# Graph-network layer on one core: group bases from one row of node numbers, and four groups ahead of the branch

## The chip, the cores and the metric

The kernel runs on one core of a Trainium2 chip. The metric is device time in microseconds (us) of one launch. The kernel before takes 200.3 us, the median of 3 runs (200.11 to 200.97).

## What is computed

A graph network updates 6250 nodes. Each of 106,250 edges (sorted by destination node) carries 96 floats; they are averaged per destination. Node features, that average and one graph row go through two linear layers with batch normalisation and ReLU between them; the sum with the node features is layer-normalised.

```python
sums = segment_sum(edge_attr, dst, num_segments=6250)
cnt = segment_sum(ones, dst, num_segments=6250)
h = concat([x, sums / maximum(cnt, 1), u[0]]) @ W1 + b1
h = relu((h - mean(h, 0)) * rsqrt(var(h, 0) + 1e-5) * gamma + beta)
out = layernorm(x + h @ W2 + b2)
```

## The kernel before

**Groups.** The edges are cut into 208 groups of 512 (128 partitions with 4 slots each). A group's destinations lie in a stretch of 40 nodes that starts at the group's base, its lowest node. DVE makes a one-hot table of 40 columns per slot (`one_hot` for one group, L822; `one_hots` for a batch of up to four, L830) by comparing `low_nodes` (0 to 39, in PSUM) with `dloc`, the destination less the base (`local_dst`, L812). TensorE (PE) sums the edges by 16 matmul records a group (`group`, L609), and DVE adds the 40 columns to `acc` at the base (`add_group`, L953). Seventeen groups are a step; step b fills about 512 nodes. In what follows group b.j is group j of step b, and add b.j its add.

**Transfers.** A step's edges come in four parts (5, 4, 4 and 4 groups, L307) into a ring that holds one step; a part of the next step is issued on SP's queue when PE has done the same part of this step (L333). SP's queue at the start: `D` (all destinations, 104 partitions by two rows of 512, L299), `low` (L300), the columns `dcols` of the first 21 groups, part 0, the rest of `dcols` (L320), parts 1 to 3 and `x_blk` (L323). ACT issues the weights (L456 to L464) when `D` has landed (L453). `xT_end` and `x_last` (L326, L327), which the end of the kernel reads, go out after step 0.

**Start.** DVE takes the smallest and the largest of each row of `D` (L807, L808): `base` and `most`. PE spreads the bases over the partitions by two matmuls with the identity (L594) between two sets of warm-up matmuls (L577). A group is bad if its base is below a bound, if it spans 40 nodes or more, or if its base is 6250 or more (L836 to L846); PE sums the bad ones (L600) and DVE writes `flag` (L859), on which every engine branches: to the path described here, or to a general one for other destinations. Two groups (`EARLY`) run on PE ahead of the branch. `base_row` (L855, L860) holds the bases as whole numbers that DVE loads as addresses of its adds. Meanwhile POOL clears `acc` (L398) and sets `cnt_rows` (L399).

**Steps.** A PSUM bank holds one group's sums (five banks, `BANKS`), so PE waits for an earlier add before it reuses one; group 0.4 needs add 0.0. `MAKE_FIRST` says after which add of step 0 DVE makes which batch of one-hots. In step 0 DVE also centres the weights after adds 8 to 10 (L887 on, needs the weights), and PE takes the vectors (L624, L631) among the last groups. From step 1 on, after add b.9, DVE makes two batches and the inverse counts of the block before (L919 to L929) ahead of add b.10; POOL centres the node features (L411, L413). From step 2 on PE does the first layer of a block after group b.9 (L638, L643).

## Time and profile before

| what | us |
|---|---|
| median of 3 runs | 200.3 |
| profiled execution, whole | 201.4 |
| its span | 199.3 |
| PE busy in the span | 175.8 |
| DVE busy in the span | 145.3 |
| ACT busy in the span | 95.6 |
| POOL busy in the span | 72.1 |

A profile lists each engine's instructions with start and duration in us from the start of the span. The chain of waits follows the end back to what released each step; "issue" in it is time in which the engine waited for nothing that the profile shows. Idle time of an engine that is not the bound costs nothing.

### The profile page before, as it was taken

What the parts mean: (1) busy time and instruction counts of PE and PEld (TensorE: products, weight loads), DVE (VectorE), ACT (ScalarE), POOL (GpSimd) and SP (SyncE); (2) the same over time, 40 slices, a digit from 0 to 9 for tenths busy, and PEclk for the clock granted to TensorE, in tenths of its full rate; (3) what the DMA queues carried; (4) which work ended last, traced back from release to release, by engine and by line L of the source; (5) the groups of instructions that cost most, each with busy time, mean ns of one, the idle gap of its engine ahead of it and who ended that gap; (6) DMA issues with size and microseconds to landing.
All of it is one profiled execution on the core that took longest, in us unless ns stands there. A gap on an engine that the chain in (4) does not pass through costs nothing.

```text
span 199.3 us, 9852 instructions
## 1 busy us (share of the span) xinstructions
PE 175.8 (88%) x3723; PEld 135.5 (68%) x3723; DVE 145.3 (73%) x494; ACT 95.6 (48%) x251; POOL 72.1 (36%) x63
## 2 busy tenths in 40 slices
PE   7665994669999999999999999999999998999940
PEld 2354993655959587786959596776958446998830
DVE  2969459457887888878788878788775564776781
ACT  2000053072471737354462727364454347999961
POOL 8700004415144260807153351708063500344650
PEclk9999669999999999999999999999999999999995
DMA  5999989975998979898998979897952000033333
GB/s 121 331 343 376 342 253 312 363 263 163 312 382 275 379 230 390 268 394 297 325 362 289 377 265 367 285 394 268 353 171 58 3 0 0 31 128 120 143 130 99
DMA packets 32693, 49.64 MB, mean 249 GB/s; under 512 B 1598, under 2 KB 29368, under 8 KB 32672
## 3 DMA queue, kind: packets, MB, share of 16 engines
q1 hardware_dynamic: 31782, 48.84, 71.6%
q10 hardware_dynamic: 890, 0.55, 1.0%
q8 instruction: 10, 0.16, 0.4%
q14 instruction: 11, 0.09, 0.1%
HBM read 46.18 MB, written 3.20 MB: 248 GB/s over the span
## 4 chain that ended last, share of the span: by engine, by line
PE 72%; issue 7%; DMA 7%; DVE 6%; ACT 4%; SPq 1%; ACTq 1%; DVEq 0%
PE seg L609 40%; PE ps_h L638 10%; PE ps_h L643 9%; DMA ring<-in_edge 7%; PE seg L697 6%; PE ps_h L660 3%; ACT ring L541 2%; DVE onehot L830 1%; ACT ring L549 1%; DVE stats L935 1%; DVE cntT L922 1%; DVE y L1088 1%; PE ps_h L631 0%; PE seg L643 0%; PE seg L723 0%
## 5 line engine op out<-in xcount | busy, mean ns | idle before, releaser
L609 PEld LDWEIGHTS seg<-onehot,ring 128*48 128x48 f32 (+1 forms) x3328 | 83.6, 127 | 23.8 <-issue 19.8
L609 PE MATMUL seg<-onehot,ring 128*48 128x52 f32 (+1 forms) x3328 | 89.2, 214 | 11.7 <-issue 6.5
L953 DVE TENSOR_TENSOR acc<-acc,seg 113x40 f32 x208 | 40.2, 193 | 29.4 <-PE seg L609 21.1
L484 ACT ACTIVATE cnt_rows<-acc 17x512 f32 (+1 forms) x44 | 27.6, 627 | 55.9 <-DVE acc L953 55.5
L411 POOL TENSOR_TENSOR x_mid<-x_blk,x_mean 128x512 f32<-128x512 f32 x12 | 12.5, 1045 | 90.7 <-ACT x_junk L470 90.7
L830 DVE TENSOR_TENSOR onehot<-ps_ft,dloc 128x640 f32<-128x640 f32 (+1 forms) x60 | 41.0, 715 | 1.5 <-issue 1.5
L697 PE MATMUL seg<-w2c,ring 128*128 128x128 f32 (+1 forms) x196 | 24.6, 280 | 2.4 <-ACT ring L541 1.8
L697 PEld LDWEIGHTS seg<-w2c,ring 128*128 128x128 f32 (+1 forms) x196 | 22.7, 191 | 4.7 <-issue 2.7
L423 POOL TENSOR_TENSOR meanT<-acc,inv_rows 113x512 f32<-113x512 f32 x11 | 23.4, 2125 | 3.7 <-ACT hT L477 2.1
L477 ACT ACTIVATE hT<-ps_h,hb 128x512 f32 (+1 forms) x23 | 15.8, 688 | 16.2 <-PE ps_h L643 16.2
L638 PE MATMUL ps_h<-xT,w1x 128*128 128x512 f32 x44 | 21.7, 616 | 0.0
L643 PE MATMUL ps_h<-meanT,w1e 113*128 113x512 f32 x46 | 21.7, 592 | 0.0
L440 POOL TENSOR_TENSOR xc<-y,yrs 128x512 f32 (+2 forms) x12 | 12.1, 1006 | 25.0 <-DVE yrs L1100 25.0
L935 DVE BATCH_NORM_STATS2 stats<-hT 128x6 f32<-128x512 f32 (+1 forms) x26 | 16.9, 653 | 4.0 <-ACT hT L477 4.0
L541 ACT ACTIVATE ring<-hT,bn_t,bn_s 128x512 f32 (+3 forms) x27 | 18.7, 744 | 0.9 <-DVE bn_t L1074 0.8
L413 POOL TENSOR_TENSOR xc<-x_mid,b2c 128x512 f32 (+2 forms) x13 | 15.8, 1217 | 2.3 <-POOL x_mid L411 2.1
L643 PEld LDWEIGHTS ps_h<-meanT,w1e 113*128 113x128 f32 x46 | 8.7, 190 | 11.0 <-issue 11.0
L470 ACT ACTIVATE x_junk<-x_blk 128x128 f32<-128x128 f32 x48 | 14.2, 297 | 2.4 <-DMA x_blk<-in_x 2.1
L498 ACT ACTIVATE xT<-ps_h 128x512 f32<-128x512 f32 x11 | 6.6, 598 | 16.5 <-PE ps_h L660 16.5
L1088 DVE TENSOR_TENSOR y<-seg,xc 128x512 f32<-128x512 f32 (+2 forms) x14 | 8.6, 618 | 7.3 <-PE seg L697 7.3
L638 PEld LDWEIGHTS ps_h<-xT,w1x 128*128 128x128 f32 x44 | 7.5, 189 | 5.8 <-issue 5.3
L1092 DVE CUSTOM_DVE_ANT_0 ring<-y 128x128 f32<-128x128 f32 (+1 forms) x36 | 10.4, 332 | 0.5
(108 smaller groups left out, 115.9 us busy)
## 6 DMA issues: line engine op xcount, KB each, us to landing
ring<-in_edge SPq DMA_DIRECT2D x37, 776.0 KB, 5.8
ring<-in_edge SPq DMA_DIRECT2D x12, 970.0 KB, 6.4
x_blk<-in_x SPq DMA_DIRECT2D x12, 256.0 KB, 4.1
out<-xc SPq DMA_DIRECT2D x11, 256.0 KB, 2.0
D<-in_dst_rows SPq DMA_DIRECT2D x1, 416.0 KB
dcols<-in_dst_cols SPq DMA_DIRECT2D x1, 374.0 KB, 8.2
xT_end<-in_xt SPq DMA_DIRECT2D x1, 309.0 KB
out<-xc SPq DMA_DIRECT2D x2, 128.0 KB, 2.9
```

The source lines that it names most:

```text
L413: pool.tensor_tensor(xc[0:n, ds(d * Q, q), :], x_mid[0:n, 0:q, :], b2c[0:n, :].unsqueeze(1).broadcast_to([n, q, DX]), ALU.add).then_inc(s_ ...
L423: pool.tensor_tensor(meanT[:, :].rearrange("f (q p) -> f q p", q=Q), acc[:, ds(d * NPB, NPB)].rearrange("f (p q) -> f q p", q=Q), inv_rows ...
L477: act.activation(hT[:, j, at], src, ACT.Identity, bias=hb[:, j:j + 1]).then_inc(s_hs, 1)
L484: ins = act.activation(cnt_rows[k:k + TC + 1, :], acc[CNT - TC:FP, ds(d * NPB, NPB)], ACT.Identity)
L541: act.activation(rT[buf][:, j, 0:n * q], hT[:, j, ds(b * NPB + q0 * P, n * q)], ACT.Relu, bias=bn_t[:, j:j + 1], scale=bn_s[:, j:j + 1]).t ...
L609: ins = pe.matmul(seg[BANKS[j]][at:at + z - a, 0:WM], ring_s[j][s][:, a:z], streamed, start=s == 0, stop=s == SLOTS - 1)
L638: pe.matmul(bank[:, :], w1x[:, j * P:(j + 1) * P], rows, start=True, stop=False)
L643: pe.matmul(bank[:, :], w1e[:, j * P:(j + 1) * P], meanT[:, :], start=False, stop=True).then_inc(s_h, 1)
L697: ins = pe.matmul(seg[buf][0:n, k * DX:(k + 1) * DX], rT[buf][:, j, k * n:(k + 1) * n], w2c[:, j, :], start=j == 0, stop=j == 1)
L830: dve.tensor_tensor(dest, nodes, where, ALU.is_equal).then_inc(s_oh, z - a)
L935: dve.bn_stats(stats[:, j, slot, :].rearrange("p b k -> p (b k)"), hT[:, j, at]).then_inc(s_st, 1)
L953: ins = dve.tensor_tensor(window, window, seg[BANKS[j]][0:FP, 0:W], ALU.add)
```

## The change

The bases no longer come from `D` but from the first destination of each group, which is in partition 0 of the columns: `row0` is that partition alone, loaded first (3.3 KB), and one copy (`tensor_copy`, whole numbers to floats) makes `base` as one row on one partition. One matmul with a row of ones spreads it. The test for the general path is made on all of `dloc`, which is now centred on 19.5: a group is bad if some value's size is 20 or more (`far`), its base below the bound or too large (`off`). It needs all columns and all of `dloc`, so the flag comes after them. Four groups run ahead of the branch. `base_row` is written from `base` in SBUF, not from PSUM. Part 0 of the edges is issued on ACT's queue, first of all; the weights wait for it; `dcols` goes ahead of parts 1 to 3, `low` behind it, `x_blk` behind part 0 of step 1, `xT_end` and `x_last` behind the loads of step 11. Four of the eight warm-up matmuls ahead of the bases go. In step 0 `local_dst` goes out of the loop, the second batch of one-hots is made ahead of the branch, and `MAKE_FIRST` changes.

```diff
-MAKE_FIRST = {-1: [(0, 1)], 0: [(0, 2)], 4: [(0, 3), (0, 4)], 9: [(1, 0), (1, 1)], 13: [(1, 2)]}
+MAKE_FIRST = {3: [(0, 2)], 5: [(0, 3), (0, 4)], 9: [(1, 0), (1, 1)], 13: [(1, 2)]}
-EARLY = 2
+EARLY = 4
+CENTRE = (W - 1) / 2
...
-            sp.dma_start(D[:, :, :], dst_rows).then_inc(s_dst, 16)
-            sp.dma_start(low[:, :], lowest).then_inc(s_low, 16)
-            soon = GPB + FIRST
-            sp.dma_start(dcols[:, 0:soon, :], dst_cols[:, 0:soon, :]).then_inc(s_dcol, 16)
+            sp.dma_start(row0[:, :, :], dst_cols[0:1, :, :]).then_inc(s_dst, 16)
+            sp.dma_start(dcols[:, 0:FIRST, :], dst_cols[:, 0:FIRST, :]).then_inc(s_dcol, 16)
+            sp.dma_start(dcols[:, FIRST:NG, :], dst_cols[:, FIRST:NG, :]).then_inc(s_dcol_rest, 16)
+            sp.dma_start(low[:, :], lowest.rearrange("(o a) t -> o (a t)", o=1)).then_inc(s_low, 16)
...
-            load_part(0, 0)
-            sp.dma_start(dcols[:, soon:NG, :], dst_cols[:, soon:NG, :]).then_inc(s_dcol_rest, 16)
             for k in range(1, len(PARTS)):
                 load_part(k, 0)
-            sp.dma_start(x_blk[:, :, :], x_g[:, 0, :, :]).then_inc(s_x, 16)
...
+                    if isinstance(b, int) and b == 0 and k == 0:
+                        load_first_x()
...
                 next_step(0, False, False)
-                load_last_x()
                 with sp.Fori(1, NB - 1) as b:
                     next_step(b, True, False)
+                load_last_x()
                 next_step(NB - 1, True, True)
...
+            a, z = PARTS[0]
+            act.dma_start(ring[:, a:z, :], edge_g[:, a:z, :]).then_inc(s_edge[0], 16)
...
-            act.wait_ge(s_dst, 16)
+            act.wait_ge(s_edge[0], 16)
...
-            warm_up(8)
+            warm_up(4)
             pe.wait_ge(s_const, 4)
             pe.wait_ge(s_base, 1)
-            for t in range(2):
-                ins = pe.matmul(ps_nm[:, BASES_AT + t:BASES_AT + NG:2], base[:, t:t + 1].broadcast_to([PAIRS, P]),
-                                ident[0:PAIRS, 0:PAIRS], start=True, stop=True)
-            ins.then_inc(s_rows, 1)
+            pe.matmul(ps_nm[:, BASES_AT:BASES_AT + NG], ones[0:1, 0:1].broadcast_to([1, P]), base[:, :],
+                      start=True, stop=True).then_inc(s_rows, 1)
             warm_up(4)
-            pe.wait_ge(s_bad, 1)
-            pe.matmul(ps_h[1][0:1, 0:2], ones[0:PAIRS, :], bad[:, 2, :], start=True, stop=True).then_inc(s_nbad, 1)
...
             for j in range(EARLY):
                 group(0, j)
+            pe.wait_ge(s_bad, 2)
+            pe.matmul(ps_h[1][0:1, 0:4], ones[:, :], bad[:, :], start=True, stop=True).then_inc(s_nbad, 1)
...
-            dve.tensor_copy(low_nodes, iota[:, 0:W]).then_inc(s_nodes, 1)
+            dve.tensor_scalar(low_nodes, iota[:, 0:W], CENTRE, None, ALU.subtract).then_inc(s_nodes, 1)
             dve.wait_ge(s_dst, 16)
-            dve.tensor_reduce(base[:, :], D[:, :, :].bitcast(mybir.dt.uint32), AX.X, ALU.min).then_inc(s_base, 1)
-            dve.tensor_reduce(most[:, :], D[:, :, :], AX.X, ALU.max).then_inc(s_most, 1)
+            dve.tensor_copy(base[:, :], row0[:, :, 0]).then_inc(s_base, 1)
...
             local_dst(0, FIRST)
...
             one_hot(0, 0)
             one_hot(0, 1)
             one_hot(0, 2)
             one_hot(0, 3)
-            local_dst(FIRST, GPB + FIRST)
+            dve.wait_ge(s_base, 1)
+            dve.tensor_scalar(base_row[0:1, 0:NB, 0:GPB],
+                              base[0:1, 0:STEP_GROUPS].rearrange("o (b g) -> o b g", g=GPB),
+                              0.0, float(N - 1), ALU.max, ALU.min).then_inc(s_brow, 1)
+            dve.tensor_scalar(base_row[0:1, NB, 0:REST], base[0:1, STEP_GROUPS:NG],
+                              0.0, float(N - 1), ALU.max, ALU.min).then_inc(s_brow, 1)
+            dve.wait_ge(s_low, 16)
+            dve.tensor_tensor(off[:, :], base[:, :], low[:, :], ALU.is_lt).then_inc(s_lowb, 1)
+            dve.wait_ge(s_lowb, 1)
+            dve.scalar_tensor_tensor(off[:, :], base[:, :], float(N), off[:, :], ALU.is_ge,
+                                     ALU.add).then_inc(s_lowb, 1)
+            dve.wait_ge(s_dcol_rest, 16)
+            local_dst(FIRST, NG)
+            dve.wait_ge(s_far0, 2)
+            dve.wait_ge(s_lowb, 2)
+            dve.tensor_reduce(bad[0:1, 3:4], off[:, :], AX.X, ALU.max).then_inc(s_bad, 1)
+            dve.wait_ge(s_dloc, 2)
+            whole, part = LAST_E // SLOTS, LAST_E % SLOTS
+            dve.tensor_reduce(far[:, 0:1], dloc[:, 0:NG - 1, :], AX.XY, ALU.max,
+                              apply_absolute_value=True).then_inc(s_far, 1)
...
+            dve.wait_ge(s_far, 3)
+            dve.tensor_scalar(bad[:, 0:3], far[:, :], W / 2, None, ALU.is_ge).then_inc(s_bad, 1)
+            dve.wait_ge(s_nbad, 1)
+            dve.tensor_reduce(x_mean[0:1, 0:1], ps_h[1][0:1, 0:4], AX.X, ALU.add).then_inc(s_far, 1)
+            dve.wait_ge(s_far, 4)
+            dve.tensor_scalar(flag[0:1, 0:1], x_mean[0:1, 0:1], 0.5, None, ALU.is_ge).then_inc(s_flag, 1)
+            one_hots(0, 1)
...
             def step(b, dense, at):
-                if not dense:
-                    one_hots(b, MAKE_FIRST[-1][0][1])
                 for j in range(GPB):
                     add_group(b, j, at[j])
-                    if not dense and j == 2:
-                        dve.wait_ge(s_dcol_rest, 16)
-                        local_dst(GPB + FIRST, NG)
```

Where the diff shows the four single one-hots in a row, the code before has the sum of the bad ones, `base_row` and the flag between the second and the third.

## Rows read from the trace of the kernel before

**Rows 1.** Page, 40 slices of the span, tenths: mean busy share of the DMA engines.

```profile
DMA  5999989975998979898998979897952000033333
```

**Rows 2.** Table by stretches: start:end, length, busy us (records) of each engine, PEclk, DMA.

```profile
20.20:28.00 7.80, 7.80 (x166) 7.61 (x168) 3.66 (x16) 0.99 (x2) 0.00 (x0) 0.56 0.90 295
28.00:40.00 12.00, 7.62 (x283) 7.11 (x281) 8.24 (x25) 3.41 (x13) 4.45 (x3) 1.00 1.00 331
100.00:110.00 10.00, 9.95 (x259) 7.42 (x259) 8.66 (x26) 4.79 (x14) 4.45 (x3) 1.00 0.96 326
```

**Rows 3.** Chain of waits in order of time: start us, us, what.

```profile
3.54 13.43 DMA ring<-in_edge
...
18.42 1.77 issue
...
22.76 0.94 PE ps_h L631 x4
23.70 6.24 PE seg L609 x176
...
32.34 1.23 DVE cntT L922
...
51.18 3.88 PE seg L609 x160
```

**Rows 4.** Timeline, SP's queue: start us, us, engine, line, operation, out<-in.

```profile
0.75 0.44 SPq L299 DMA_DIRECT2D D<-in_dst_rows  x1
```

**Rows 5.** Timeline, DVE, start to second batch; idle before in brackets.

```profile
5.10 1.22 DVE L807 TENSOR_REDUCE base<-D 104x2 f32<-104x1024 uint32 x1 [2.76 <-DMA D<-in_dst_rows]
...
7.68 0.99 DVE L839 TENSOR_SCALAR bad<-span 104x2 f32<-104x2 f32 x1
...
8.79 0.17 DVE L812 TENSOR_TENSOR dloc<-dcols,seg 128x16 f32<-128x16 int32 x1
...
8.99 0.56 DVE L822 TENSOR_TENSOR onehot<-ps_ft,dloc 128x160 f32<-128x160 f32 x2
...
9.57 0.35 DVE L855 TENSOR_SCALAR base_row<-seg 1x204 int32<-1x204 f32 x1
9.84 0.13 DVE L859 TENSOR_SCALAR flag<-x_mean 1x1 int32<-1x1 f32 x1
...
12.16 0.82 DVE L830 TENSOR_TENSOR onehot<-ps_ft,dloc 128x640 f32<-128x640 f32 x1 [1.52 <-issue]
12.90 0.18 DVE L953 TENSOR_TENSOR acc<-acc,seg 113x40 f32 x1
...
14.07 0.92 DVE L812 TENSOR_TENSOR dloc<-dcols,seg 128x748 f32<-128x748 int32 x1
```

**Rows 6.** Timeline, POOL, the two long clears and one later operation.

```profile
2.54 5.63 POOL L398 MEMSET acc<- 113x6656 f32 x1
8.13 0.51 POOL L399 MEMSET cnt_rows<- 128x512 f32 x1
...
32.27 1.27 POOL L413 TENSOR_TENSOR xc<-x_mid,b2c 128x512 f32 x1 [0.20 <-POOL x_mid L411]
```

**Rows 7.** One line's instructions: duration ns min/median/max, first and last start.

```profile
L922 DVE TENSOR_SCALAR cntT<-cntT x11: 174/332/1224, 32.3 to 146.2; 128x16 f32<-128x16 f32 x11
```

**Rows 8.** Timeline, PE, bases, warm-up, sum of the bad groups, first groups.

```profile
6.47 1.15 PE L594 MATMUL seg<-ident,base 104*128 104x104 f32 x4 [1.41 <-DVE base L807]
7.42 1.91 PE L577 MATMUL ps_h<-warm 128*128 128x512 bf16 x4
9.26 0.19 PE L600 MATMUL ps_h<-bad,ones 104*1 104x2 f32 x2
9.82 1.44 PE L609 MATMUL seg<-onehot,ring 128*48 128x52 f32 x32 [0.37 <-DMA ring<-in_edge]
```

**Rows 9.** The warm-up line's matmuls: near the end (18) and at the start (12).

```profile
L577 PE MATMUL ps_ft<-warm x18: 379/379/390, 161.7 to 165.3; 128*128 128x512 bf16 x18
...
L577 PE MATMUL ps_h<-warm x12: 609/634/634, 1.5 to 8.7; 128*128 128x512 bf16 x12
```

More of the change, by code:

```diff
@@ L40 @@
 BANKS = [0, 1, 2, 3, 0, 1, 4, 2, 3, 0, 1, 4, 2, 0, 1, 3, 4]
-EARLY = 2
+EARLY = 4
+CENTRE = (W - 1) / 2
+LAST_E = E - (NG - 1) * GE
 R = F + 1
@@ L55 @@
 assert MARGIN <= AT_VISIT < AT_STATISTICS[0] < AT_STATISTICS[1]
+assert LAST_E % SLOTS and 0 < LAST_E < (P - 1) * SLOTS
 assert NG == 2 * PAIRS and 0 < REST <= min(PARTS[0][1], FIRST, BATCHES[0][1]) and ACC_W >= N + W
@@ L144, in gnn_kernel @@
         stats = sb("stats", [P, 2, NB + 1, 6])
-        D = sb("D", [PAIRS, 2, GE], i32)
+        row0 = sb("row0", [1, NG, SLOTS], i32)
         dcols = sb("dcols", [P, NG, SLOTS], i32)
         dloc = sb("dloc", [P, NG, SLOTS])
-        base = sb("base", [PAIRS, 2])
-        most = sb("most", [PAIRS, 2])
-        span = sb("span", [PAIRS, 2])
-        low = sb("low", [PAIRS, 2])
-        bad = sb("bad", [PAIRS, 3, 2])
+        base = sb("base", [1, NG])
+        far = sb("far", [P, 3])
+        low = sb("low", [1, NG])
+        off = sb("off", [1, NG])
+        bad = sb("bad", [P, 4])
         base_row = sb("base_row", [1, NB + 1, 20], i32)
@@ L214, in gnn_kernel @@
         s_brow = sem("s_brow")
-        s_most = sem("s_most")
+        s_far0 = sem("s_far0")
+        s_far = sem("s_far")
+        s_lowb = sem("s_lowb")
         s_bad = sem("s_bad")
@@ L830, in one_hots @@
                 dve.tensor_tensor(dest, nodes, where, ALU.is_equal).then_inc(s_oh, z - a)
-            dve.wait_ge(s_base, 1)
-            dve.wait_ge(s_low, 16)
-            dve.tensor_tensor(bad[:, 0, :], base[:, :], low[:, :], ALU.is_lt)
-            dve.wait_ge(s_most, 1)
-            own(dve.tensor_tensor(span[:, :], most[:, :], base[:, :], ALU.subtract))
-            own(dve.tensor_scalar(bad[:, 1, :], span[:, :], float(W), None, ALU.is_ge))
-            dve.scalar_tensor_tensor(bad[:, 1, :], base[:, :], float(N), bad[:, 1, :], ALU.is_ge,
-                                     ALU.add).then_inc(s_most, 1)
             dve.wait_ge(s_rows, 1)
@@ L844, in _ @@
             local_dst(0, FIRST)
-            dve.wait_ge(s_most, 2)
-            dve.tensor_tensor(bad[:, 2, :], bad[:, 0, :], bad[:, 1, :], ALU.add).then_inc(s_bad, 1)
+            dve.wait_ge(s_nodes, 1)
             dve.wait_ge(s_dloc, 1)
-            dve.wait_ge(s_nodes, 1)
             one_hot(0, 0)
             one_hot(0, 1)
-            dve.wait_ge(s_nbad, 1)
-            dve.tensor_reduce(x_mean[0:1, 0:1], ps_h[1][0:1, 0:2], AX.X, ALU.add).then_inc(s_most, 1)
-            dve.tensor_scalar(base_row[0:1, 0:NB, 0:GPB],
-                              ps_nm[0:1, BASES_AT:BASES_AT + STEP_GROUPS].rearrange("o (b g) -> o b g", g=GPB),
-                              0.0, float(N - 1), ALU.max, ALU.min).then_inc(s_brow, 1)
@@ L858, in _ @@
-            dve.wait_ge(s_most, 3)
-            dve.tensor_scalar(flag[0:1, 0:1], x_mean[0:1, 0:1], 0.5, None, ALU.is_ge).then_inc(s_flag, 1)
-            dve.tensor_scalar(base_row[0:1, NB, 0:REST], ps_nm[0:1, BASES_AT + STEP_GROUPS:BASES_AT + NG],
-                              0.0, float(N - 1), ALU.max, ALU.min).then_inc(s_brow, 1)
             one_hot(0, 2)
             one_hot(0, 3)
-            local_dst(FIRST, GPB + FIRST)
+            dve.wait_ge(s_base, 1)
+            dve.tensor_scalar(base_row[0:1, 0:NB, 0:GPB],
+                              base[0:1, 0:STEP_GROUPS].rearrange("o (b g) -> o b g", g=GPB),
+                              0.0, float(N - 1), ALU.max, ALU.min).then_inc(s_brow, 1)
@@ new lines, in _ @@
+            dve.wait_ge(s_dcol_rest, 16)
[7 more added lines that the diff above has]
+                              apply_absolute_value=True).then_inc(s_far, 1)
+            dve.tensor_reduce(far[0:whole, 1:2], dloc[0:whole, NG - 1, :], AX.X, ALU.max,
+                              apply_absolute_value=True).then_inc(s_far, 1)
@@ new lines, in _ @@
+            dve.tensor_reduce(far[0:whole + 1, 2:3], dloc[0:whole + 1, NG - 1, 0:part], AX.X, ALU.max,
+                              apply_absolute_value=True).then_inc(s_far, 1)
+            dve.wait_ge(s_far, 3)
[4 more added lines that the diff above has]
+            dve.tensor_scalar(flag[0:1, 0:1], x_mean[0:1, 0:1], 0.5, None, ALU.is_ge).then_inc(s_flag, 1)
@@ L961, in step @@
                     add_group(b, j, at[j])
-                    if not dense and j == 2:
-                        dve.wait_ge(s_dcol_rest, 16)
-                        local_dst(GPB + FIRST, NG)
                     for ahead, batch in (MAKE_AT if dense else MAKE_FIRST).get(j, []):
-                        if not dense and (ahead, batch) == (1, 1):
-                            dve.wait_ge(s_dloc, 3)
                         if (b + ahead) * GPB + BATCHES[batch][0] < NG:
```

15 lines of the change are left out of this document (10 added, 5 removed).

## The prediction

> **What bounds the kernel now.** I read the table by stretches first. Between 100 and 110 us PE is busy 9.95 of 10 us at the full clock [rows 2]: there a step costs what PE costs, and nothing in this change touches its work. The steps before and after look alike from some 45 us on. So the change can only act on the head, and its worth is the time by which the steady steps start earlier or later. What the head waits for I read in the chain, in order of time. Until 16.97 the chain is the edges' first transfers (3.54 + 13.43) [rows 3]. Then it is PE: an idle piece of 1.77 us at 18.42 that nothing in the profile explains, 0.94 us of matmuls for the vectors, and 6.24 us of groups that end at 29.94 with group 1.9 [rows 3]. Most of those groups ran at the low clock: between 20.2 and 28.0 PE was busy all the time at a granted 0.56, and from 28.0 on at 1.00 [rows 2]. After 29.94 DVE's work ahead of add 1.10 is on the chain, one piece of which is 1.23 us for a sixteen-column operation [rows 3]. DMA is full or nearly so to 40 us [rows 1], but from 17 us on the next load waits for PE to free the ring, so it follows PE.
>
> The profiled execution took 201.4 us, its span 199.3 and 2.1 around it; that is 1.1 above the median of 200.3. I work the difference out on the trace and put it on the median.
>
> I use group 1.9 as the milepost: 29.94 now. What comes after it (DVE's block, two steps' worth of waits, then the steady steps) stays in order.
>
> **The base copy.** Now `D` (416 KB) lands at 5.10, one reduction of 1.22 us gives the bases at 6.3, PE spreads them (1.15 us), and the first add starts at 12.90 [rows 5, 8]. Afterwards `row0` is first in SP's queue, issued at 0.75 [rows 4]; it lands somewhere between the end of that issue, 1.2, and 5.1, when the big `D` landed [rows 4, 5]. Take 3.2. Then `tensor_copy` has 208 numbers to move; the nearest row is L855 with 204 on one partition, 0.35 us [rows 5]. So 3.55, were it free to run.
>
> I do not think it is. POOL clears `acc` from 2.54 to 8.17 and sets `cnt_rows` from 8.13 to 8.64 [rows 6]. In that time DVE's L839, a `tensor_scalar` of two columns with both sides in SBUF, took 0.99 us and ended at 8.67, 0.03 after POOL [rows 5, 6]; a small one beside no POOL work, L859, took 0.13 [rows 5]. L922 has the same pattern: 0.17 at its best and 1.22 at its worst [rows 7], and the worst one (32.34 to 33.57) ended 0.03 after POOL's L413 (32.27 to 33.54) [rows 3, 6]. So an operation of this kind, one source in SBUF and its result in SBUF, waits for POOL to finish, and it did not get in between POOL's two clears. The base copy has one source in SBUF and its result in SBUF. It is a copy with a change of type, which no row shows beside POOL, so its cost is bounded by 0.35 us (free, done at 3.55) and by the end of the clears (done at 8.67, 5.1 us later). I take 8.67, because L839 and L922 are nearest to it in operands. Before, the bases' reduction ran beside the same clear in 1.22 us [rows 5], so this wait would be new.
>
> The Trainium skill, page "SBUF — State Buffer", section "Who interferes with whom", speaks against the change here: it says that copy, cast and tensor_scalar can take the port pair that VectorE shares with GpSimd, and that the second to ask is blocked for the whole instruction, while reductions never are. L839, L922 and the untouched L807 agree with it; by this rule the sum is the one with 8.67, and without it the first rival's.
>
> **From the bases to the first add.** From 8.67: the spread, 1.2 (two matmuls of 104 columns took 1.15 with their start [rows 8]; one of 208 is as many columns), 9.87. `local_dst` of four groups 0.17, four one-hots at 0.28 (0.56 for two) [rows 5], 11.2. PE meanwhile does four warm-ups, 1.91 by the row [rows 8], till 11.8, then groups 0.0 to 0.3 at the low clock, 2.7 us (0.68 each, below), till 14.5. Part 0 of the edges landed by 9.82 with `D` ahead of it, and PE waited for it [rows 8]; without `D` it lands earlier, and PE is ready at 11.8. So the 416 KB are saved on a transfer that isn't last any more. DVE goes on: `base_row` 0.35 and 0.13, two comparisons on `off` of 0.35 each (204 columns on one partition) [rows 5], 12.4; `local_dst` of the rest, 816 columns against 748 in 0.92 [rows 5], 1.0, 13.4; the maximum of `off` 0.35, that of `dloc`, 828 columns against 1024 in 1.22 [rows 5], 1.0, three small ones at 0.13 to 0.17, 0.5 together, 15.2. Neighbours overlap by about 0.1 (L807's 1.22 ends at 6.32, the next ran from 6.24; half of the twelve or so are free to overlap), less 0.6: 14.6, as late as PE's groups. PE sums the bad ones, 0.19 and as much for the signals, DVE adds and writes the flag, 0.3: 15.3, against 9.97 now (9.84 + 0.13) [rows 5, 8]. The branch costs DVE 1.52 of issue [rows 5]; the second batch of one-hots (0.82) hides in it. First add at 16.8, now 12.90: **3.9 us later**. The rest of `dcols` is needed at 12.4. `D`, `dcols` and parts 0 to 2, 3.4 MB, had landed at 16.97 [rows 3], 15.8 us after the first issue; `dcols` and part 0 are 1.4 MB, by that rate there at 7.7, so it hides.
>
> **From the first add to group 1.9.** There are 23 groups, 0.4 to 1.9. At the full clock a group is 0.39 us (3.88 for 160 records, ten groups [rows 3]). At the low one it is 0.68: from 20.2 to 28.0, 7.80 less 0.94 for the vectors, over 162 records or 10.1 groups [rows 2, 3]. Now the stretch takes 29.94 - 12.90 = 17.0: 9.0 of work, 1.8 of issue, 0.9 of vectors, 2.9 for ten slow groups (0.29 each), and 2.4 for parts 1 and 2, still on their way, and for DVE's late `local_dst` (0.92 at 14.07) [rows 3, 5]. These 2.4 go: part 2 landed at 16.97 with `D` ahead of it and the weights beside it [rows 3], and is now due at group 0.9, near 20; `local_dst` is out of the loop. The issue piece stays; I take it as it is, since its place in the code moves by less than one group. What remains open is how many groups are slow: none gives 16.8 + 0.2 + 9.0 + 1.8 + 0.9 = 28.7; all 23 give 35.4. The clock was low until PE had worked nearly without a break from 6.47 into the first groups: warm-ups took 634 ns at the start and 379 near the end [rows 8, 9]. It fell after the idle piece at 18.42 and stayed low for 7 us of solid work [rows 2, 3]. Afterwards PE works without a break from 8.8 to 14.5, which may raise it, then has one small matmul until 16.8, which may drop it, then eight groups in a row. I take six slow groups, 4 us, nearer to the ten of now than to none: +1.7, 30.4. So group 1.9 comes **0.5 us later**.
>
> **The rest.** Step 1's part 0 is issued after group 0.4, 3.9 us later than now, into a queue that has run empty; its 0.99 MB are 3.0 us of traffic at 326 GB/s [rows 2], and its first group is due twelve groups and the issue piece later, 8 us on. With the cover gone, PE would wait for what is missing. `x_blk` goes behind it, and ACT asks for it only after add 1.2. The weights go out when part 0 lands, at 9.8 at the latest, in place of 5.1 with `D`: up to 4.7 us later. DVE asks for them after add 0.8, which moves by up to 3.9, so their margin shrinks by 0.8 at most; if it is gone, DVE stalls by the rest of 0.8. `xT_end` and `x_last`, 362 KB, leave the stretch from 25 to 30, where loads wait for PE, and come in at step 11, whose loads are ahead of them in the queue; the reader comes after step 12's groups. Both ways nothing waits, so I take 0, and their 1.1 us of traffic as the bound. DVE's L922 in step 1 may meet POOL a little earlier and lose 0.33 in place of 1.22 [rows 7]: from 0 to -0.9. I take half, since the meeting hangs on a few tenths: -0.5.
>
> **Sum.** +3.9 (first add) -2.4 (no late parts, no `local_dst`) -1.2 (six slow groups in place of ten, 0.29 each) +0.2 (the wait for add 0.0) = +0.5; -0.5 (L922) = 0.0. Against 201.4 this is 201.4, on the median 200.3. I say **200.3**, with a range of its own of 199.2 to 201.4 (three or four slow groups more or less, 0.29 each).
>
> **Rivals.**
>
> *The copy isn't blocked* (0.20). For it: no row shows a copy with a change of type, nor one on a single partition, beside POOL. Bases at 3.55, spread 4.8, one-hots 6.1, `base_row` and `off` 7.3, tests 10.1 (11.9 if `base_row`, which now reads SBUF, waits for POOL where the copy did not); but the sum of the bad ones stands behind four slow groups on PE, which start when part 0 lands, 9.0 to 9.8, so 12.0, flag 12.4, first add 13.9: 2.9 earlier than in the forecast. **197.4.**
>
> *The clock stays full from the first add on* (0.16). For it: the unbroken work from 8.8 to 14.5. Against it: the 2.3 us pause behind it, longer than the 1.77 after which it fell now. No slow groups: -1.7. **198.6.**
>
> *PE is slow all through step 0* (0.24). Place: the pause from 14.5 to 16.8, followed by the issue piece at group 0.12 as now. All thirteen groups of step 0 slow in place of six, +2.0, and in step 1 perhaps some more, up to ten groups or 2.9. It decides once more than about nine of the 23 are slow. **202.3**, up to 205.2.
>
> **How the numbers follow.** 0.5% of 200.3 is 1.0 us, about what a measurement of this kernel can tell from no change. Faster: 0.20 + 0.16 = 0.36. Same: the forecast, 0.40. Slower: 0.24. The range takes in the first rival with 197.2 and the third up to 202.8; beyond it lies the worse half of the third and the free end of the first, under 2 in 10.
>
> **What would show it.** Right: the base copy ends within 0.1 us of POOL's L399 and shows some 5 us; the flag comes near 15.3 and the first add near 16.8; PE waits for no edges in step 0; group 1.9 near 30. Wrong: a copy of about 0.35 us near 3.5, and a first add before 14.5. The third rival shows in the granted clock between 17 and 28 us. If the first parts land after 17, or PE's issue piece at group 0.12 grows or goes, the sum is wrong in that term.

## The result, and the profile after

The changed kernel took 204.97 us (median of 4 runs, 203.37 to 206.31) against 200.63 for the kernel before: a ratio of 1.026, interval 1.016 to 1.035. Forecast were 200.3 us and a range up to 202.8, so the time lies above the range. A ratio is of undisturbed runs alone (those over 1.5% above their kernel's fastest are left out), so it can differ a little from the ratio of two medians, and the profiles of the kernel before and of runs 1, 5, 8 and 11 are of runs left out. The profiled execution of the changed kernel is the longest of the four: 206.3 us with a span of 204.2, against 201.4 and 199.3, so 4.9 us longer.

Up to the first add the profile follows the forecast. The timeline of the changed kernel, DVE (start us, us, engine, line, operation; idle before in brackets), answers to [rows 5]:

```profile
2.25 6.51 DVE L816 CAST base<-row 1x208 f32<-1x208 int32 x1
...
13.30 0.99 DVE L869 TENSOR_REDUCE far<-dloc 128x1 f32<-128x828 f32 x1
...
15.09 0.14 DVE L880 TENSOR_SCALAR flag<-x_mean 1x1 int32<-1x1 f32 x1
...
16.96 0.43 DVE L970 TENSOR_TENSOR acc<-acc,seg 113x40 f32 x2 [1.00 <-issue]
```

The same view for POOL, answering to [rows 6]:

```profile
2.54 5.63 POOL L406 MEMSET acc<- 113x6656 f32 x1
8.13 0.51 POOL L407 MEMSET cnt_rows<- 128x512 f32 x1
```

The base copy is there as a cast of 208 numbers that takes 6.51 us and ends at 8.76, 0.12 after POOL's second clear (8.64). The flag is written at 15.23 (forecast 15.3), the first add starts at 16.96 (forecast 16.8; 12.90 before).

PE, the same view, answering to [rows 8]:

```profile
8.91 1.03 PE L603 MATMUL seg<-base,ones 1*128 1x208 f32 x2 [5.55 <-DVE base L816]
...
11.68 2.10 PE L614 MATMUL seg<-onehot,ring 128*48 128x52 f32 x64
14.68 0.19 PE L625 MATMUL ps_h<-bad,ones 128*1 128x4 f32 x2 [0.90 <-DVE bad L876]
17.31 6.10 PE L614 MATMUL seg<-onehot,ring 128*48 128x52 f32 x144 [2.44 <-DVE acc L970]
...
25.85 0.57 PE L638 MATMUL ps_h<-vecs,w1u 64*128 64x1 f32 x4 [1.05 <-DVE vecs L892]
```

Chain of waits of the changed kernel in order of time, answering to [rows 3]. After the vectors' matmuls at 25.85 come 188 records of groups, which end 0.26 us into group 1.10; the first layer after group 2.9 (L645, L650) stands beside that of step 3. A piece "ahead of" a group, here and below, lies inside it: 13 of the 16 records of 1.10 are done when the piece at 31.02 starts, and 11 of those of 2.8 at 41.28.

```profile
26.42 4.60 PE seg L614 x188
31.02 2.35 issue
...
41.28 3.08 issue
...
45.51 3.71 PE ps_h L645 x4
49.22 2.25 PE ps_h L650 x4
...
58.89 1.91 PE ps_h L645 x4
60.80 1.72 PE ps_h L650 x4
```

Table by stretches (start:end, length, busy us and records of each engine, PEclk, DMA share, GB/s), answering to [rows 2]:

```profile
17.30:22.85 5.55, 5.54 (x128) 5.55 (x130) 4.51 (x16) 0.00 (x0) 0.00 (x0) 0.50 0.63 196
22.85:31.00 8.15, 7.10 (x264) 6.76 (x260) 5.91 (x27) 2.40 (x4) 0.00 (x0) 1.00 0.94 318
31.00:37.00 6.00, 3.65 (x69) 3.33 (x69) 5.09 (x13) 1.57 (x10) 4.21 (x3) 0.72 0.95 309
...
43.30:50.20 6.90, 5.84 (x27) 3.15 (x27) 3.62 (x8) 0.36 (x3) 2.30 (x2) 0.51 0.65 200
100.00:110.00 10.00, 10.00 (x261) 7.52 (x257) 8.50 (x26) 5.67 (x15) 4.05 (x3) 1.00 0.98 347
```

The granted clock was at its lower level (0.50, 1.2 GHz) from 16 to 22.85 us, as forecast in kind, and then twice more, from 33.1 to 36.5 and from 43.3 to 50.2, where the kernel before had 1.00.

**Where the 4.9 us lie.** By PE's signal at the end of a group, 1.9 ended at 30.76 (29.93 before): 0.83 later. Group 2.10 ended at 51.99 (48.18): 3.81 later, so the way from 1.9 to 2.10 is 2.98 longer. The steady steps keep that, 4.2 later at the second layer (L704, 170.59 against 166.38, L697 before), and the tail is 0.7 longer, all of it behind the last DVE operation (its end at 200.00 against 195.80). One row of the table by stretches for just that way, the kernel before and then the changed one:

```profile
29.93:48.18 18.25, 12.00 (x309) 9.14 (x305) 12.54 (x33) 6.38 (x22) 6.77 (x5) 1.00 0.91 299
```

```profile
30.76:51.99 21.23, 15.79 (x308) 11.57 (x304) 11.94 (x35) 7.09 (x24) 6.68 (x5) 0.76 0.80 264
```

The same matmuls (309 and 308 records) took 12.00 us of PE before and 15.79 after: +3.79. PE's idle time there, length less busy, fell from 6.25 to 5.44: -0.81. So in these two executions the excess is PE's busy time, beside a granted clock of 0.76 in place of 1.00.

That is the profiled execution, and the clock of the others differs. Over the whole span the mean granted clock of the changed kernel's eight runs (these and those of run 5) goes with the time: 206.31 and 206.47 us at 0.949, both of them the profiled ones, down to 201.99 at 0.992. But the run at 0.975 took 203.37 us, still 2.0 above the kernel before's profiled run at 0.973 (201.4). So the profiles show the clock's part at its largest, and a part of the loss seems to be there without it.

### The profile page after: what moved, and what is told of

Same layout as the page of the kernel before. It is cut to its first block, busy times and chain, and to the rows that moved or that the text cites. A ratio compares the mean times of both kernels' runs of the same rounds, so it can differ in the third digit from the quotient of the medians.

```text
span 204.2 us, 9840 instructions
## 1 busy us (share of the span) xinstructions
PE 176.4 (86%) x3716; PEld 135.9 (67%) x3717; DVE 149.6 (73%) x496; ACT 95.6 (47%) x251; POOL 71.9 (35%) x63
## 4 chain that ended last, share of the span: by engine, by line
PE 73%; DVE 11%; issue 8%; ACT 4%; DVEq 1%; ACTq 1%
PE seg L614 40%; PE ps_h L645 11%; PE ps_h L650 10%; PE seg L704 6%; PE ps_h L667 3%; DVE base L816 3%; ACT ring L551 2%; ACT ring L559 1%; DVE acc L970 1%; DVE stats L952 1%; DVE y L1096 1%; DVE onehot L838 1%; PE seg L603 1%; DVE onehot L830 0%; DVE far L869 0%
## 5 line engine op out<-in xcount | busy, mean ns | idle before, releaser
L704 PE MATMUL seg<-w2c,ring 128*128 128x128 f32 (+1 forms) x196 | 24.6, 280 | 2.4 <-ACT ring L551 1.8
L704 PEld LDWEIGHTS seg<-w2c,ring 128*128 128x128 f32 (+1 forms) x196 | 22.7, 191 | 4.7 <-issue 2.7
L487 ACT ACTIVATE hT<-ps_h,hb 128x512 f32 (+1 forms) x23 | 15.8, 688 | 20.6 <-PE ps_h L650 20.6
L645 PE MATMUL ps_h<-xT,w1x 128*128 128x512 f32 x44 | 23.5, 660 | 0.0
L650 PE MATMUL ps_h<-meanT,w1e 113*128 113x512 f32 x46 | 22.3, 606 | 0.0
L650 PEld LDWEIGHTS ps_h<-meanT,w1e 113*128 113x128 f32 x46 | 9.2, 199 | 11.9 <-issue 11.9
L645 PEld LDWEIGHTS ps_h<-xT,w1x 128*128 128x128 f32 x44 | 8.0, 201 | 6.4 <-issue 5.8
```

The costliest lines, as they stand in the source:

```text
L487: act.activation(hT[:, j, at], src, ACT.Identity, bias=hb[:, j:j + 1]).then_inc(s_hs, 1)
L645: pe.matmul(bank[:, :], w1x[:, j * P:(j + 1) * P], rows, start=True, stop=False)
L650: pe.matmul(bank[:, :], w1e[:, j * P:(j + 1) * P], meanT[:, :], start=False, stop=True).then_inc(s_h, 1)
L704: ins = pe.matmul(seg[buf][0:n, k * DX:(k + 1) * DX], rT[buf][:, j, k * n:(k + 1) * n], w2c[:, j, :], start=j == 0, stop=j == 1)
```

## The experiments

**Theory A**: the base copy's wait for POOL makes the head late, and the lateness with what it does to PE's clock is the loss. **Theory B**: the longer test ahead of the flag and the moved loads are the loss, and the copy's wait is covered. After the first four runs a second question came up, where the idle pieces of PE come from that no wait explains (theories C, D, F, G and H in the expectations). All times are medians. Expected texts stand as written ahead of each run.

**1. Bases by a reduction.** The changed kernel with one operation replaced.

```diff
-            dve.tensor_copy(base[:, :], row0[:, :, 0]).then_inc(s_base, 1)
+            dve.tensor_reduce(base[:, :], row0[:, :, 0:1].bitcast(mybir.dt.uint32), AX.X, ALU.min).then_inc(s_base, 1)
```

> The changed kernel with one operation replaced: the bases come out of row0 by a reduction over one element in place of the copy with a change of type; all else is as changed. Theory A (the loss is the copy's wait for POOL, 6.5 us in the trace, and what that lateness does to the flag and the clock): the reduction takes about 0.35 us and ends before 3; base_row, still from SBUF to SBUF, now waits for POOL till about 8.7; the flag comes near 12.5 in place of 15.2, the first add near 14.2 in place of 17.0, and the time falls by 2 to 4 us, to 201 to 203. Theory B (the loss is the longer test ahead of the flag and the loads that were moved, and the copy's wait is covered by the edges' transfers): the time stays within 1 us of the changed kernel's, 204 to 206.

Measured 201.04 us (before 200.89; ratio 1.005, 0.999 to 1.012). DVE's timeline:

```profile
2.25 0.52 DVE L816 TENSOR_REDUCE base<-row 1x208 f32<-1x208 uint32 x1
...
6.63 2.14 DVE L851 TENSOR_SCALAR base_row<-base 1x204 int32<-1x204 f32 x1
...
14.29 0.43 DVE L970 TENSOR_TENSOR acc<-acc,seg 113x40 f32 x2 [0.99 <-issue]
```

Beside the same clear the reduction takes 0.52 us. The wait is only handed on in part: `base_row`, which also reads and writes SBUF, now runs until POOL is done (6.63 + 2.14 = 8.77). The first add comes 2.7 us earlier than in the changed kernel, and the time falls by 3.9 (by 2.7 against run 5).

**2. The same, and `base_row` from PSUM,** as the kernel before has it.

```diff
-                              base[0:1, 0:STEP_GROUPS].rearrange("o (b g) -> o b g", g=GPB),
+                              ps_nm[0:1, BASES_AT:BASES_AT + STEP_GROUPS].rearrange("o (b g) -> o b g", g=GPB),
...
-            dve.tensor_scalar(base_row[0:1, NB, 0:REST], base[0:1, STEP_GROUPS:NG],
+            dve.tensor_scalar(base_row[0:1, NB, 0:REST], ps_nm[0:1, BASES_AT + STEP_GROUPS:BASES_AT + NG],
```

> As e1_reduce, and base_row is read from PSUM as before the change, so that no operation ahead of the flag but the last small one has both sides in SBUF with a single source. Theory A: base_row takes 0.35 near 6 us, the flag comes at 10.5 to 11.2, the first add near 12.5, no later than in the kernel before (12.9), with the edges already there; time 198 to 201. Theory B: the same 204 to 206 as the changed kernel, or at most 1 us less.

Measured 198.39 us (ratio 0.986, 0.977 to 0.995). DVE's timeline:

```profile
2.25 0.51 DVE L816 TENSOR_REDUCE base<-row 1x208 f32<-1x208 uint32 x1
6.69 0.35 DVE L851 TENSOR_SCALAR base_row<-seg 1x204 int32<-1x204 f32 x1
...
12.57 0.43 DVE L970 TENSOR_TENSOR acc<-acc,seg 113x40 f32 x2 [0.99 <-issue]
```

With no DVE operation waiting for POOL ahead of the flag the whole idea of the change pays: the first add is 0.3 us earlier than before the change, group 1.9 ends at 26.31 (29.93 before), and the kernel is faster than both.

**3. POOL waits for the copy.** The copy stays; POOL starts its long clear behind it.

```diff
+            pool.wait_ge(s_base, 1)
```

(ahead of the clear of `acc`, L406.)

> The changed kernel with one wait added on POOL: it clears acc only after the bases are written. The copy stays as changed. Theory A: the copy takes about 0.2 to 0.35 us at 2.3 to 2.7; POOL clears acc from about 2.7 to 8.4 and base_row waits for it till about 8.9; flag near 12.7, first add near 14.4, time as e1_reduce, 201 to 203. If the copy still took 6 us with POOL idle beside it, the wait for POOL would not be its cause. Theory B: 204 to 206.

Measured 201.24 us (ratio 0.996, 0.990 to 1.003). DVE's timeline, and POOL's:

```profile
2.25 0.47 DVE L817 CAST base<-row 1x208 f32<-1x208 int32 x1
6.73 1.80 DVE L852 TENSOR_SCALAR base_row<-base 1x204 int32<-1x204 f32 x1
```

```profile
2.77 5.64 POOL L407 MEMSET acc<- 113x6656 f32 x1 [0.18 <-DVE base L817]
```

The very same cast takes 0.47 us in place of 6.51 when POOL's clear comes behind it, and the time falls as in run 1. So the copy is not slow; it waits.

**4. The kernel before, with a held copy.** An unneeded copy ahead of the bases' reduction in the kernel before.

```diff
+            dve.tensor_copy(y[0][0:1, 0, :], iota[0:1, 0:P]).then_inc(s_hold, 1)
```

> The kernel before with one added operation: ahead of the reduction that makes the bases, DVE copies 128 floats of one partition from SBUF to SBUF into a buffer that nobody reads then. Theory A: the copy waits for POOL from about 5.1 to 8.7, the bases come at 9.9 in place of 6.3, flag and first add move by about 3.5 us, and the time rises by 1.5 to 4 us, to 202 to 204.5. Theory B (late bases are covered by the edges' transfers): within 1 us of the kernel before.

Measured 203.6 us (ratio 1.010, 1.005 to 1.015). DVE's timeline:

```profile
5.01 3.72 DVE L808 COPY y<-iota 1x128 f32<-1x128 f32 x1 [2.66 <-DMA D<-in_dst_rows]
5.15 3.58 DVE L809 TENSOR_REDUCE base<-D 104x2 f32<-104x1024 uint32 x1
```

The wait alone, with no other part of the change, costs the kernel before 1% (ratio) to 1.3% (medians). Its first add comes at 15.33 (12.90 before), its 1.9 at 30.64 and its 2.10 at 50.74: it loses 0.7 us up to 1.9 and 1.9 more behind it. The bases come at 8.73, with the end of the copy, not at the 9.9 that I expected, so the first add moves by 2.4 us and not by 3.5. Runs 1 to 4 carry A and speak against B, but they show a loss behind 1.9 that A as I had put it does not explain.

**5. The changed kernel again,** as the measure for runs 6 to 8.

> The changed kernel itself, a second time, so that the three kernels beside it have their measure on the same chip, and so that there is a second profile of it. In the first profile its PE lay idle 2.35 us ahead of group 1.10 and 3.08 us ahead of group 2.8 with no wait that the profile shows, and the granted clock was at half for 3.4 us after the first of these and for 6.8 us after the second; group 2.10 ended 21.2 us after group 1.9, where the kernel before took 18.25 us. Theory C: the 3.0 us lost there are the clock, and the clock falls after idle pieces that last over two microseconds. By C the second profile shows 1.9 to 2.10 near 18.5 us where it has one half-clock stretch of 3.4 us there, near 20.2 us where it has two, and near 21 us where it has three. Theory D (something that waits for late data there): the length of 1.9 to 2.10 stays near 21 us whatever the clock. Time 203.4 to 206.3 us.

Measured 203.72 us (before 199.69; ratio 1.018, 1.009 to 1.026). The second profile repeats the first: idle pieces of 1.97 us ahead of 1.10 and 3.35 ahead of 2.8, and 21.29 us from 1.9 to 2.10. With 10.2 us at the lower clock this is what C gave, and D gave the same; the table below run 12 tells them apart.

**6. PE's program made longer.** 128 instructions more, in time in which PE waits for the bases.

```diff
             warm_up(4)
+            for _ in range(64):
+                pe.matmul(ps_h[0][0:1, 0:1], warm[:, 0:1], warm[:, 0:1], start=True, stop=True)
```

> The changed kernel with 64 multiplications of one column by one (64 weight loads, 64 matmuls) after the four warm-ups, in the time in which PE waits for the bases (3.4 to 8.9 us): no wait and no transfer is changed, PE's program only has 128 instructions more ahead of the groups. A group is 16 matmuls and 16 weight loads, so 128 instructions are four groups. Theory F: the idle pieces without a wait are PE waiting for its own instructions, which come in pieces of a fixed size, so they lie at fixed places in PE's program; they move four groups earlier, from ahead of 1.10 to ahead of about 1.6, and from ahead of 2.8 to about 2.4, and each ends 1.3 to 1.6 us after the end of a packet of the instruction queue, as in all profiles so far. Theory D (data or buffers come late there): they stay ahead of 1.10 and 2.8. Time: F gives no sign for it (the pieces remain), within 2 us of the changed kernel; D the same time.

Measured 201.72 us (ratio 1.010, 1.003 to 1.018), 2.0 less than run 5 (the two ratios' intervals overlap), with the first add at the same 16.96. PE's timeline from step 1 on:

```profile
35.66 4.71 PE L616 MATMUL seg<-onehot,ring 128*48 128x52 f32 x127 [2.03 <-DVE acc L972]
41.01 2.25 PE L616 MATMUL seg<-onehot,ring 128*49 128x52 f32 x81 [0.64 <-issue]
```

The idle piece ahead of 2.8 is gone; there is one of 0.64 us, ahead of 2.4, four groups earlier, as F says, and it ends 1.33 us after a packet of the instruction queue, as F says too. The one ahead of 1.10 is gone too; its place by F, ahead of 1.6, shows none, so the size of a piece changes with the place. What is left in step 1 is PE's wait for an add, ahead of 1.14. The way from 1.9 to 2.10 takes 15.84 us, though 1.9 itself comes 0.6 later than in run 5.

**7. Late loads back.** `x_blk` ahead of the branch, `xT_end` and `x_last` behind step 0.

```diff
+            sp.dma_start(x_blk[:, :, :], x_g[:, 0, :, :]).then_inc(s_x, 16)
...
                 next_step(0, False, False)
+                load_last_x()
                 with sp.Fori(1, NB - 1) as b:
                     next_step(b, True, False)
-                load_last_x()
```

> The changed kernel with the first block of x loaded ahead of the branch, behind the last edge part, and the late-used loads put behind step 0, as the kernel before has them. Theory A (the copy's wait and the delay of groups from it are the loss, the moved loads cost nothing): within 1 us of the changed kernel. Theory B (the moved loads cost): 2 us and more below the changed kernel, 201 to 203 us.

Measured 204.29 us (ratio 1.020, 1.011 to 1.028): 0.6 above run 5, within their scatter. No cost of the moved loads shows, and the 2 us and more that B gave them are not there; B's other half, the test, is run 8.

**8. A shorter test.** The large reduction over the first four groups' columns, so most groups are not tested.

```diff
-            dve.tensor_reduce(far[:, 0:1], dloc[:, 0:NG - 1, :], AX.XY, ALU.max,
+            dve.tensor_reduce(far[:, 0:1], dloc[:, 0:FIRST, :], AX.XY, ALU.max,
```

> The changed kernel with the distance test over the first four groups' columns alone in its large reduction (the other groups are left out of the test; the sums are the same). The reduction over all groups lies between 12 and 15 us on DVE ahead of the flag. Theory A and the prediction's sum: what is ahead of the flag moves the flag and the first addition by as much, some 1 to 1.5 us, and the time by the part of it that step 1 keeps, 0.5 to 1.5 us below the changed kernel. Theory G (the test lies beside other waits, edge part 0 or the clears): the first addition stays at 17.0 us and the time within 0.5 us.

Measured 203.06 us (ratio 1.015, 1.006 to 1.023). DVE's timeline:

```profile
13.31 0.15 DVE L869 TENSOR_REDUCE far<-dloc 128x1 f32<-128x16 f32 x1
...
14.87 0.15 DVE L878 TENSOR_REDUCE x_mean<-ps_h 1x1 f32<-1x4 f32 x1 [1.08 <-PE ps_h L625]
```

The reduction is 0.84 us shorter, and the flag comes 0.04 earlier (15.19 for 15.23). DVE now waits 1.08 us for PE's sum of the bad ones, which stands behind the four early groups. That is G; what I expected by the sum of the prediction was wrong here. In the changed kernel the test and the four groups end nearly together, so a shorter test alone moves neither flag nor first add (16.92); earlier groups alone were not tried. The time is 0.7 below run 5's, which their scatter covers, so G's half microsecond is neither met nor refuted.

**9. The kernel before, with PE's program made longer** by the same 64 lines behind its eight warm-ups.

> The kernel before with 64 multiplications of one column by one (128 instructions, four groups' worth) on PE behind its eight warm-ups; they end some 0.2 us after the bases are there, which edge part 0 covers (0.37 us). Theory F (PE waits for its own instructions at fixed places of its program): the idle pieces without a wait lie ahead of 0.12, 1.10, 2.0 and 2.8 in the kernel before; here they come four groups earlier, near 0.8, 1.6, 1.13 and 2.4, or are hidden there. If the place of these pieces is worth two microseconds by itself, the time moves from that of the kernel before by 1 to 2 us, and down if the piece at 1.13 falls into PE's wait for DVE there (1.8 us in the kernel before). Theory D: pieces and time stay, within 0.5 us.

Measured 199.37 us against 200.23 (ratio 1.002, 0.998 to 1.006): no difference that the ratio can tell, so the 1 to 2 us that I allowed for the place of the pieces do not show. PE's timeline:

```profile
17.41 1.94 PE L611 MATMUL seg<-onehot,ring 128*49 128x52 f32 x74 [1.01 <-issue]
...
27.71 2.96 PE L611 MATMUL seg<-onehot,ring 128*48 128x52 f32 x119 [1.24 <-issue]
34.02 4.57 PE L611 MATMUL seg<-onehot,ring 128*48 128x52 f32 x121 [2.77 <-DVE acc L955]
39.47 2.25 PE L611 MATMUL seg<-onehot,ring 128*48 128x52 f32 x87 [0.89 <-issue]
```

The pieces that lay ahead of 0.12, 1.10, 2.0 and 2.8 now lie ahead of 0.8, 1.6 and 2.4, and the one due at 1.13 has gone into PE's wait for DVE ahead of 1.14. Three moved by four groups and the fourth is covered. F holds; D, under which they would have stayed, falls.

**10 and 11. Run 2's kernel, with 64 and with 32** of these lines between the four early groups and the sum of the bad ones, where PE waited 1.6 us.

> The changed kernel with the bases by a reduction and the clamped bases from PSUM (198.4 us, 1.9 at 26.3 us), and 64 multiplications of one column by one on PE between the four early groups and the sum for the flag, where PE waited 1.6 us. Theory F: the idle pieces ahead of 1.10 (2.4 us) and 2.1 (2.5 us) come four groups earlier, near 1.6 and 1.14; the second then lies beside PE's wait for DVE's additions, so 1.9 to 2.10 takes 16 to 17 us in place of 18.1: 196 to 198 us. Theory D: 198.4 to 198.6 us.

> The same with 32 in place of 64 (64 instructions, two groups). Theory F: idle pieces near 1.8 and 1.16; 197 to 199 us, as the second is partly beside PE's wait for DVE. Theory D: 198.4 to 198.6 us.

Measured with 64: 197.43 us (195.64 to 198.51; ratio 0.992, 0.987 to 0.997); with 32: 196.22 (194.74 to 198.58; ratio 0.985, 0.978 to 0.993), both against 200.23. PE's timeline with 64, then with 32:

```profile
26.15 2.90 PE L614 MATMUL seg<-onehot,ring 128*49 128x52 f32 x113 [1.10 <-issue]
32.17 3.30 PE L614 MATMUL seg<-onehot,ring 128*48 128x52 f32 x127 [2.53 <-DVE acc L972]
36.83 2.25 PE L614 MATMUL seg<-onehot,ring 128*49 128x52 f32 x81 [1.36 <-issue]
```

```profile
28.71 3.75 PE L614 MATMUL seg<-onehot,ring 128*49 128x52 f32 x82 [2.79 <-issue]
33.84 3.83 PE L614 MATMUL seg<-onehot,ring 128*48 128x52 f32 x157 [0.79 <-DVE acc L972]
39.09 1.52 PE L614 MATMUL seg<-onehot,ring 128*48 128x52 f32 x51 [1.42 <-issue]
```

Run 2's piece ahead of 1.10 now lies ahead of 1.6 with 64 and of 1.8 with 32. Its piece ahead of 2.1 would fall to 1.14 and 1.16: with 64 PE waits for an add there, and with 32 none shows. A further piece lies ahead of 2.4 and 2.6, four and two groups ahead of the 2.8 of the changed kernel. So the place follows the length of the program, two groups for each 64 instructions. The time with 32 is below the 197 to 199 us that I expected. Both kernels beat the two of this case. That they beat run 2 as well (198.39, beside a kernel before of 200.89) is within the scatter.

**12. Half of the edge bytes** in every load after step 0; later edges are partly those of step 0.

```diff
-                        load_part(k, b + 1)
+                        load_part(k, b + 1, P // 2)
```

> The changed kernel with every edge load after step 0 cut to half of the partitions, so that half of the later edges' data stays that of step 0 (the sums are other numbers, the work on the engines is the same). Theory H: PE's instruction pieces come late because they queue behind the edge loads; with half of the bytes the packets start earlier, the idle pieces ahead of 1.10 and 2.8 shrink from 2.35 and 3.08 us to under 1.5 us, and no drop of the granted clock follows. Rival: the fetch is asked for at a fixed place and takes its time in any case, and the pieces stay at 2.2 to 3.1 us.

One run, 203.0 us. PE's timeline:

```profile
33.11 1.43 PE L614 MATMUL seg<-onehot,ring 128*48 128x52 f32 x51 [2.08 <-issue]
37.74 3.00 PE L614 MATMUL seg<-onehot,ring 128*49 128x52 f32 x121 [0.86 <-issue]
43.53 1.15 PE L614 MATMUL seg<-onehot,ring 128*49 128x52 f32 x21 [2.79 <-issue]
```

From 1.9 to 2.10 the transfers ran at 151 GB/s in place of 264, and the pieces are still 2.08 and 2.79 us, not under 1.5. So H falls as I put it, and the clock fell at the second piece alone (from 43.1). But over that stretch the DMA engines' busy share fell only from 0.80 to 0.71, so the run halves the bytes and not the queues' work; that the packets queue behind edge loads at all is not excluded. The rival's 2.2 to 3.1 us hold for the second piece and nearly for the first.

**The way from 1.9 to 2.10 in all profiles.** Each line is one row of the table by stretches, from the end of 1.9 to the end of 2.10; PE's idle time is length less busy. The work is 308 to 310 records throughout.

| kernel | length us | PE busy us | PE idle us | PEclk |
|---|---|---|---|---|
| before | 18.25 | 12.00 | 6.25 | 1.00 |
| 10 | 15.64 | 11.75 | 3.89 | 1.00 |
| 11 | 14.98 | 12.78 | 2.20 | 0.92 |
| 2 | 18.10 | 13.19 | 4.91 | 0.91 |
| 3 | 18.74 | 13.45 | 5.29 | 0.91 |
| 8 | 19.65 | 13.62 | 6.03 | 0.91 |
| 12 | 19.02 | 13.27 | 5.75 | 0.91 |
| 9 | 16.68 | 13.02 | 3.66 | 0.90 |
| 6 | 15.84 | 13.17 | 2.67 | 0.89 |
| 1 | 20.23 | 14.89 | 5.34 | 0.83 |
| 4 | 20.10 | 14.91 | 5.19 | 0.83 |
| 7 | 20.39 | 14.91 | 5.48 | 0.83 |
| changed | 21.23 | 15.79 | 5.44 | 0.76 |
| changed again (5) | 21.29 | 15.97 | 5.32 | 0.76 |

PE's busy time follows the granted clock: near 12 at 1.00, 12.8 to 13.6 at about 0.9, 14.9 at 0.83, 15.8 to 16.0 at 0.76, whatever the loads, the test or the head are. The rest of the length is idle time, from 2.20 to 6.25, and it changes with where the idle pieces fall. This is C's clock with a second term beside it, the idle time; C's two microseconds as a bound do not hold ("What stays open"). D's late data is not needed.

## Why the prediction was wrong

**What bounds the head, and the copy's wait: right.** The copy ended 0.09 us after the forecast 8.67; runs 1 and 3 show from both sides that it was POOL (0.52 for a reduction beside the clear, 0.47 for the cast ahead of it). The Trainium skill, page "SBUF — State Buffer", section "Who interferes with whom", has copies and casts block behind GpSimd and reductions not; the 6.51, 0.47 and 0.52 us agree.

**From the bases to the first add: right.** Flag 15.23 for 15.3, first add 16.96 for 16.8. The early groups did not run at the slow pace throughout (27 records in the microsecond from 11.7, then 47 in the 1.1 from 12.7) and ended at 13.8, not 14.5, but the test ended where it was expected; run 8 shows how close the two were.

**From the first add to 1.9: right in the sum, by luck.** Forecast 30.4, measured 30.76. No edges were waited for. Eight groups were slow (128 records between 17.30 and 22.85 at 0.50), not six: 2 x 0.29 = +0.6. The idle piece that I left at 1.8 did not come, which the prediction names as a sign that its sum is wrong in that term: PE was busy 5.54 of 5.55 us up to 22.85, and all of its idle time from there to 31.00 (8.15 less 7.10) is the wait of the next term: -1.8. That PE waited 1.05 us for DVE's vectors in step 0 I had not in the sum: +1.05. Errors of up to 1.8 us cancelled.

**The L922 term (-0.5): right on DVE, worth nothing.** By the line's instructions (ns, least, median and most), answering to [rows 7], it takes 0.34 us at most now, 0.88 less than its 1.22:

```profile
L939 DVE TENSOR_SCALAR cntT<-cntT x11: 175/329/344, 33.4 to 150.4; 128x16 f32<-128x16 f32 x11
```

But PE stood inside 1.10 until 33.38, in its own idle piece, so DVE's gain there lay beside it.

**"What comes after it ... stays in order": this step failed.** I had read the way behind 1.9 in the profile of before as given, when its PE clock of 1.00 and its idle pieces were the outcome of one program at one place. In the changed kernel two pieces of 2.35 and 3.08 us stand where pieces of 1.01, 1.55 and 1.87 and a wait for DVE of 1.82 had stood; the clock fell inside each of the two (at 33.1 and 43.3), and the first layer behind 2.9 took 3.71 + 2.25 us in place of 1.91 + 1.72. In the kernel before, PE's timeline:

```profile
31.10 1.53 PE L609 MATMUL seg<-onehot,ring 128*49 128x52 f32 x57 [1.01 <-issue]
...
35.03 1.60 PE L609 MATMUL seg<-onehot,ring 128*48 128x52 f32 x61 [1.82 <-DVE acc L953]
38.19 3.12 PE L609 MATMUL seg<-onehot,ring 128*48 128x52 f32 x120 [1.55 <-issue]
43.17 0.85 PE L609 MATMUL seg<-onehot,ring 128*48 128x52 f32 x27 [1.87 <-issue]
```

The way from 1.9 to 2.10, which I had put at no change, is +2.98 us of the 4.9 in these profiles. Another 0.83 was lost up to 1.9. The last 1.1 lies behind 2.10, 0.4 of it in the steady steps and 0.7 behind the last DVE operation; its cause stays open.

**The third rival** had the mechanism, PE idle and then at the lower clock, and up to 205.2 us, but it put the loss among the groups up to 1.9. There the clock was back at 22.85, and 1.9 ended 0.36 us from the forecast. The profiled loss came with two more falls in steps 1 and 2. The first rival is what run 1 (the copy free, `base_row` blocked) and run 2 (both free) built: first adds at 14.29 and 12.57 against 13.9, 201.0 and 198.4 us against 197.4.

So the copy's wait is the cause that can be taken away: without it the same change is level with the kernel before (runs 1 and 3) or faster (run 2). By the medians 2.7 us off the first add (runs 1 and 3) take 2.5 to 3.9 us off the time, and 2.4 on it (run 4) add 2.0 to 2.7: about one for one. How much of that is the delay itself and how much the clock differs from run to run; between the profiles of the changed kernel and run 3 it is 2.8 us of delay at 1.9 (30.76 against 27.96) and 2.3 of PE's busy time behind it (15.79 against 13.45).

**What stays open.** The length of an idle piece, 0.6 to 3.35 us, goes with the start of an instruction packet (last section); why that start varies is not settled. Neither is why the clock stayed up across pieces of 2.41 us (run 2, ahead of 1.10), 2.26 (run 3, ahead of 2.8) and 2.08 (run 12, ahead of 1.10), and fell behind others of about that length and below it: 1.97 in run 5, and 1.77 at 18.42 in the kernel before. No run changed the clock alone, so its price rests on the table's comparison. The runs of one kernel lie up to 5 us apart, those of the kernel before up to 8.6, and only one execution of each set was profiled. In the changed kernel the time goes with the mean clock; in the 24 runs of the kernel before beside runs 9 to 12 it does not (197.43 us at 0.969, 203.71 at 0.967).

## What to carry to other kernels

Ahead of a small operation on DVE that others wait for, look at what POOL is doing: here a cast beside a long clear cost the rest of that clear (6.51 us), a reduction of the same numbers half a microsecond. When a change moves a head that runs through straight-line code, don't carry the idle pieces and the granted clock behind it over from the old profile; compare PE's busy time for the same count of records, and give the range a term for both. Set a profile's granted clock beside that of the other runs before taking its loss for the kernel's. And where a profile moves by a few microseconds, lengthen one engine's program by some instructions in its idle time and see what moves with them: here the way from 1.9 to 2.10 changed by 1.6 us (run 9) to 5.4 (run 6), though no time did by more than its scatter.

## What the runs showed of the hardware that was not expected

PE's idle pieces without a wait belong to places in its program. In the kernel before those ahead of 1.10, 2.0 and 2.8 stand 118 (57 + 61) and 120 group matmuls apart, nearly eight groups, and eight groups are 256 instructions (16 matmuls and 16 weight loads each); 128 or 64 instructions more ahead of them move them four or two groups earlier (runs 6, 9, 10, 11). That they are the loading of PE's own instructions is argued from this and from the packets: in the fourteen profiles each of the 36 pieces of 0.6 us or more ends 1.2 to 1.8 us after the end of a packet of 16,384 bytes of one instruction queue. How long PE stands goes with the packet's start: 0.49 to 1.51 us before PE stops in the kernel before (pieces of 1.01 to 1.87 us), 0.03 before and 0.77 after it in the changed kernel (2.35 and 3.08). The packet of the piece at 41.28 is in the DMA view of 42.0 to 43.1 us of the changed kernel (queue, kind: packets, MB, share):

```profile
q8 instruction: 1, 0.02, 5.6%
```

The Trainium skill, page "Runtime: NRT & Kernel Launch", section "Instruction fetch mechanics", says that instructions come in blocks of 16 KiB, 256 instructions, and that crossing a block is mostly hidden. The spacing and the packets' size agree; in this kernel's first pass through its steps the crossing isn't hidden, with pieces of up to 3.35 us, and from 52 us on, in the loop's later passes, the profile of the changed kernel has none over 0.25 us.

A fall of the clock at such a piece can cost most of the piece's length again: in the changed kernel it fell within the piece of 3.08 us and stood at 0.51 to 50.2 us, and the eight records of the first layer took 2.3 us more than in step 3 (5.96 against 3.63). The Trainium skill, page "TensorE: Matmul & The Clock Gate", section "HAM oscillation — how this bites in real kernels", describes this for waits on DMA; here it fell at idle pieces for which the profile shows no wait, though not at each of them.
